# Four of ten tiles of a path's products are added by TensorE in PSUM, and W is turned in the first group

### What does this kernel compute?

```python
# x: 10000 x 512, edge_attr: 5000 x 512, path_indices: 64 x 3, segments of 32
x1 = x_nodes[src].reshape(-1, 16, 32)
x2 = x_edges.reshape(-1, 16, 32)
i1, i2, i3 = path_indices[:, 0], path_indices[:, 1], path_indices[:, 2]
contrib = path_coeffs[None, :, None] * x1[:, i1, :] * x2[:, i2, :]
edge_out = zeros.at[:, i3, :].add(contrib)            # 5000 edges x 512
out = zeros.at[dst].add(edge_out.reshape(-1, 512))    # sum over the edges of a node
x = layernorm(x + out)
# then: agg = segment_sum(x[src], dst); h = where(indeg > 0, agg, x) @ W.T + b;
# relu, batch norm over the nodes; x = layernorm(x + h)
```

### Which lines change?

VectorE still makes each product for all ten tiles, but adds it to the message rows for six tiles only (128 x 192). For the other four tiles TensorE adds the product: a matmul with the identity, 128 columns, accumulates it into four PSUM banks held open for the group, at an address that TensorE's own registers give. The ring has six products instead of four, and VectorE waits every second product until TensorE is done with the slot. At the start of a group four small matmuls with zero operands open the banks, at its end four close them; ScalarE then copies the four tiles to the message rows. The tile sums of the group before are spread by program order: one behind every fourth path, from the twelfth on. W is turned inside the first group's path, into other banks, and kept in SBUF as well, for the later subtraction. GpSimd and ScalarE zero six tiles of a group instead of ten.

```diff
--- before.py
+++ after.py
@@ -101,10 +101,13 @@
         x_edge = [arena[:, (2 + k) * GW:(3 + k) * GW] for k in range(2)]
         msg = [arena[:, (4 + k) * GW:(5 + k) * GW] for k in range(2)]
         msg_tiles = arena[:, 4 * GW:6 * GW]
+        RING = 6
+        PT = 4
+        VT = GT - PT
         w_at = 6 * GW + 16
         prod_at = w_at + KD * D
-        prod = [arena[:, prod_at + k * GT * EXT:prod_at + (k + 1) * GT * EXT] for k in range(4)]
-        coef_at = prod_at + 4 * GT * EXT
+        prod = [arena[:, prod_at + k * GT * EXT:prod_at + (k + 1) * GT * EXT] for k in range(RING)]
+        coef_at = prod_at + RING * GT * EXT
...
@@ -117,8 +120,8 @@
         scr_b = arena[:, 3 * (QB - 1):4 * (QB - 1)]
         dst_at = coef_at + 5 * NPATH + 4
         dst_b = arena[:, dst_at:dst_at + QB]
-        apart = arena[:, dst_at + QB + 1:dst_at + QB + 1 + BATCH * P]
-        assert dst_at + QB + 1 + BATCH * P <= NT * D
+        assert dst_at + QB <= NT * D
+        w_kept = arena[:, w_at:w_at + KD * D].rearrange("p (k q) -> p k q", k=KD)
         wload = arena[:, w_at:w_at + KD * D].rearrange("p (c i) -> p c i", c=KD)
         assert 5 * GW + QB <= w_at
...
+        apart = xT[:].rearrange("p k c q -> p (k c q)")[:, 0:BATCH * P]
...
@@ -185,9 +189,10 @@
 
         p_t = [bank("p_t0"), bank("p_t1")]
         p_z = [bank("p_z0"), bank("p_z1")]
-        p_sum = [bank("p_sum0"), bank("p_sum1")]
-        p_misc = bank("p_misc")
-        p_tab = bank("p_tab")
+        p_big = es.enter_context(nc.psum_tensor("p_big", [P, 4 * D], F32))
+        p_sum = [p_big[:, 0:D], p_big[:, D:2 * D]]
+        p_misc = p_big[:, 2 * D:3 * D]
+        p_tab = p_big[:, 3 * D:4 * D]
         H = D // 2
         halves = [slice(0, H), slice(H, D)]
 
@@ -196,7 +201,7 @@
             return (p_t + p_z)[2 * (j % 2) + h][:, 0:H]
 
         p_out = p_t + p_z + p_sum
-        p_w = [p_misc, p_tab] + p_sum
+        p_w = p_t + p_z
         sum_total = p_misc[:, 0:KD]
         turned = WT[:, 1, P:2 * P]
         scale_shift = WT[:, 0, 16 * KD:18 * KD].rearrange("p (k c) -> p k c", c=KD)
...
                     pool.wait_ge(S["sum_done"], 2 * ENDS[g - 2])
-                pool.memset(msg[g % 2][:, 0:SIZES[g] * D], 0.0).then_inc(S["group_zeroed"], 1)
+                pool.memset(msg[g % 2][:, 0:VT * D], 0.0).then_inc(S["group_zeroed"], 1)
...
@@ -574,19 +579,56 @@
                     pe.matmul(p_edge(j, h), ident0[:], ring[:, j % 4, halves[h]], start=True, stop=False)
                 same_products(t, j, 0, rows)
 
+            def tile_sum(t):
+                at = (t - t // GT * GT) * D
+                if t % GT >= VT:
+                    pe.wait_ge(S["big_out"], PT * (t // GT) + t % GT - VT + 1)
+                sum_tile(t, t, [msg[t // GT % 2][:, at + h * H:at + h * H + H] for h in range(2)], t // 4)
+
+            zero_l = ident0[0:1, 0:P // 2].bitcast(BF16)
+            zero_r = ident0[0:1, 0:P].bitcast(BF16).unsqueeze(1).broadcast_to([1, 2, 2 * P])
+
+            def open_or_close(first):
+                for b in range(4):
+                    mm = pe.matmul(p_big[:, b * D:(b + 1) * D], zero_l, zero_r, start=first, stop=not first)
+                return mm
+
+            pe.wait_ge(S["cols_ready"], 4)
+            pe.wait_ge(S["path_ready"], 1)
+
+            def turn_w(k):
+                pe.wait_ge(S["w_loaded"], 16)
+                for c in range(KD):
+                    mm = pe.transpose(p_w[k][:, c * P:(c + 1) * P], wload[:, c, k * P:(k + 1) * P], ident[:])
+                mm.then_inc(S["wt_psum"], 1)
+
+            words = [pe.alloc_register(f"peword{w}") for w in range(NPATH // 2)]
+            pe.load(words, path_w)
+            word = {}
             for g in range(NG):
-                if g == 1:
-                    pe.wait_ge(S["w_loaded"], 16)
-                    pe.wait_ge(S["cols_ready"], 4)
-                    for k in range(KD):
-                        for c in range(KD):
-                            mm = pe.transpose(p_w[k][:, c * P:(c + 1) * P], wload[:, c, k * P:(k + 1) * P], ident[:])
-                        mm.then_inc(S["wt_psum"], 1)
-                for t in range(STARTS[g], ENDS[g]):
-                    at = (t - STARTS[g]) * D
-                    sum_tile(t, t, [msg[g % 2][:, at + h * H:at + h * H + H] for h in range(2)], t // 4)
+                if g:
+                    pe.wait_ge(S["big_out"], PT * g)
+                open_or_close(True)
+                for n in range(NPATH):
+                    if n % 2 == 0:
+                        word[0] = pe.snap(words[n // 2], min_val=0, max_val=EXT * SEGS ** 6 - 1)
+                    to = pe.snap((word[0] >> (4 * (3 * (n % 2) + 2) - 2)) & ((SEGS - 1) * PT * EXT), min_val=0,
+                                 max_val=(SEGS - 1) * PT * EXT)
+                    pe.wait_ge(S["path_step"], 2 * NPATH * g + max(2 * n, 1))
+                    pe.matmul(p_big[:, bass.ds(to, PT * EXT)], ident[:], prod[(NPATH * g + n) % RING][:, VT * EXT:GT * EXT],
+                              start=False, stop=False).then_inc(S["added"], 1)
+                    if not g and n % 8 == 7 and n >= 32:
+                        turn_w((n - 32) // 8)
+                    if g and n % 4 == 3 and n < 4 * GT + 8 and n > 8:
+                        if n == 11:
+                            pe.wait_ge(S["w_kept"], KD)
+                        tile_sum((g - 1) * GT + (n - 8) // 4)
+                if g == NG - 1:
+                    tile_sum(STARTS[g])
+                open_or_close(False).then_inc(S["big_closed"], 1)
+            for t in range(STARTS[-1] + 1, ET):
+                tile_sum(t)
             pe.wait_ge(S["table_float"], 1)
-            pe.wait_ge(S["W_lo_ready"], KD)
             pe.transpose(p_tab[:, 0:NT], tab_rows, ident[0:NT, 0:NT]).then_inc(S["table_sum"], 1)
 
 
...
         @block.scalar
         def _(act):
             act.wait_ge(S["consts"], 6)
-            act.activation(msg[0].rearrange("p (a q) -> p a q", q=P), ones[:].unsqueeze(1).broadcast_to([P, GT * KD, P]),
+            act.activation(msg[0][:, 0:VT * D].rearrange("p (a q) -> p a q", q=P), ones[:].unsqueeze(1).broadcast_to([P, VT * KD, P]),
                            ACT.Copy, scale=0.0).then_inc(S["first_group_zeroed"], 1)
...
@@ -740,13 +782,25 @@
                 for q in range(STARTS[g] // BATCH, ENDS[g] // BATCH):
                     same16_batch(q)
                 same_matrix(STARTS[g], STARTS[g], 0)
-                if g == 1:
+                if g == 0:
                     for k in range(KD):
                         act.wait_ge(S["wt_psum"], k + 1)
                         act.copy(W_hi[:, k, :], p_w[k][:]).then_inc(S["wt_ready"], 1)
+                    for k in range(KD):
+                        act.copy(w_kept[:, k, :], p_w[k][:]).then_inc(S["w_kept"], 1)
+                if g < NG - 1:
+                    act.wait_ge(S["big_closed"], g + 1)
+                for c in range(PT if g < NG - 1 else 0):
+                    act.copy(msg[g % 2][:, (VT + c) * D:(VT + c + 1) * D].rearrange("p (r s) -> p r s", s=EXT),
+                             p_big[:].rearrange("p (r t s) -> p r t s", t=PT, s=EXT)[:, :, c, :]).then_inc(S["big_out"], 1)
                 act.wait_ge(S["path_done"], ENDS[g])
                 for t in range(STARTS[g], ENDS[g]):
                     at = (t - STARTS[g]) * D
+                    c = t - STARTS[g] - 1
+                    if g == NG - 1 and 0 <= c < PT:
+                        act.wait_ge(S["big_closed"], NG)
+                        act.copy(msg[g % 2][:, (VT + c) * D:(VT + c + 1) * D].rearrange("p (r s) -> p r s", s=EXT),
+                                 p_big[:].rearrange("p (r t s) -> p r t s", t=PT, s=EXT)[:, :, c, :]).then_inc(S["big_out"], 1)
                     if t:
                         carry(t, t, 0, [msg[g % 2][0:1, at + h * H:at + h * H + H] for h in range(2)])
                     if t > STARTS[g]:
@@ -956,18 +1010,20 @@
                     dve.wait_ge(S["group_zeroed"], g)
 
                 def product(n):
+                    if n % 2 == 0 and NPATH * g + n >= RING:
+                        dve.wait_ge(S["added"], NPATH * g + n - RING + 2)
                     if n % 2 == 0:
                         word[0] = dve.snap(words[n // 2], min_val=0, max_val=EXT * SEGS ** 6 - 1)
                     src, edge, to_seg[n] = (segment(word[0], n, r) for r in range(3))
                     dve.scalar_tensor_tensor(
-                        prod[n % 4].rearrange("p (t s) -> p t s", s=EXT)[:, 0:size, :], part(x_src[k], src, size),
+                        prod[(NPATH * g + n) % RING].rearrange("p (t s) -> p t s", s=EXT)[:, 0:size, :], part(x_src[k], src, size),
                         coef[:, n:n + 1], part(x_edge[k], edge, size), ALU.mult, ALU.mult).then_inc(S["path_step"], 1)
 
                 def add(n):
 
-                    to = part(msg[k], to_seg[n], size)
+                    to = part(msg[k], to_seg[n], VT)
```

(8 more changed lines are left out.)

### What did one profiled run look like?

One profiled execution on the slowest core, in us unless ns is written; L12 is line 12 of the kernel. 1 busy time (PEld: TensorE's weight loads), 2 busy tenths in 40 slices (PEclk: granted clock), 3 DMA queues, 4 the chain that ended last, 5 costly groups with the idle time before them and its releaser, 6 DMA issues.

```text
span 845.7 us, 14306 instructions
## 1 busy us (share of the span) xinstructions
PE 599.4 (71%) x2215; PEld 379.2 (45%) x2215; DVE 718.1 (85%) x1745; ACT 441.9 (52%) x976; POOL 372.4 (44%) x373
## 2 busy tenths in 40 slices
PE   0000733605407398889998999997799999999996
PEld 0000522404305276667776777775465533333331
DVE  2899999999991379889999999998588769889887
ACT  2300441423504466667776677766488625555555
POOL 6787786785202222322222322221456373454540
PEclk9999975966857699999999999999799999999998
DMA  7930862942704566667666766773799779999995
GB/s 249 379 109 10 278 212 55 298 147 78 236 1 144 173 227 227 219 232 246 242 243 235 238 243 243 247 239 108 251 275 288 249 233 322 309 313 305 309 313 201
DMA packets 97879, 188.64 MB, mean 223 GB/s; under 512 B 19096, under 2 KB 19302, under 8 KB 97450
## 3 DMA queue, kind: packets, MB, share of 16 engines
q1 hardware_dynamic: 60714, 112.15, 38.4%
q0 software_dynamic: 25856, 55.58, 22.2%
q10 hardware_dynamic: 11264, 20.49, 6.4%
HBM read 129.16 MB, written 83.78 MB: 252 GB/s over the span
## 4 chain that ended last, share of the span: by engine, by line
DVE 29%; issue 22%; DMA 16%; PE 13%; DVEq 12%; ACT 6%; POOL 1%; SPq 1%; ACTq 1%; POOLq 0%
DVE stat L997 9%; DVEq L962 7%; DMA ring<-sum,node_row 6%; DVE arena L962 5%; DMA ring<-in_x 4%; DVE acc L1055 4%; PE p_tab L634 3%; DVEq L970 3%; ACT sq L792 3%; DMA ring<-z_d,cols_i 3%; DVE arena L970 2%; DVE arena L1124 2%; PE p_t L564 2%; DMA sum<-ring 2%; PE p_z L564 2%
## 5 line engine op out<-in xcount | busy, mean ns | idle before, releaser
L450 POOL DMA_INDIRECT ring<-sum,node_row x79 | 83.5, 1057 | 216.4 <-DMA ring<-in_x 198.7
L962 DVE SCALAR_TENSOR_TENSOR arena<-arena 128x320 f32 x256 | 140.3, 549 | 9.2 <-DMA arena<-in_x,src_i 4.7
L970 DVE TENSOR_TENSOR arena<-arena 128x320 f32 x256 | 124.6, 487 | 3.2 <-DVE arena L970 1.9
L615 PE MATMUL p_z<-W_hi,x_hi 128*128 128x512 f32 (+1 forms) x316 | 123.9, 392 | 0.0
L616 PE MATMUL p_z<-W_lo,x_hi 128*128 128x512 f32 (+1 forms) x316 | 123.8, 392 | 0.0
L450 POOL DMA_INDIRECT arena<-sum,node_row x79 | 79.2, 1003 | 83.5 <-DVE arena L1124 52.2
L788 ACT ACTIVATE stdv<-mv,epsc 128x1 f32<-128x1 f32 (+1 forms) x158 | 46.5, 294 | 131.6 <-DVE mv L1001 131.3
L612 PE MATMUL p_z<-W_hi,x_lo 128*128 128x512 f32 (+1 forms) x316 | 92.9, 416 | 22.7 <-DVE x_lo L1020 17.8
L564 PE MATMUL p_t<-arena,same 128*128 128x256 f32 x80 | 24.6, 436 | 118.2 <-ACT arena L707 89.1
L612 PEld LDWEIGHTS p_z<-W_hi,x_lo 128*128 128x128 f32 (+1 forms) x316 | 53.4, 188 | 45.4 <-issue 38.0
L564 PEld LDWEIGHTS p_t<-arena,same 128*128 128x128 f32 x80 | 16.9, 217 | 122.3 <-issue 90.2
(11 more groups left out here) (177 smaller groups left out, 1347.4 us busy)
## 6 DMA issues: line engine op xcount, KB each, us to landing
ring<-in_x SPq DMA_DIRECT2D x78, 256.0 KB, 2.7
x_d<-ring SPq DMA_DIRECT2D x78, 256.0 KB, 2.7
z_d<-arena SPq DMA_DIRECT2D x78, 256.0 KB, 2.0
ring<-x_d SPq DMA_DIRECT2D x78, 256.0 KB, 4.7
sum<-ring SPq DMA_DIRECT2D x60, 256.0 KB, 4.1
out<-xT ACTq DMA_DIRECT2D x26, 256.0 KB, 4.8
out<-WT ACTq DMA_DIRECT2D x26, 256.0 KB, 4.7
out<-acc ACTq DMA_DIRECT2D x26, 256.0 KB, 4.3
```

Source lines behind the costliest of these rows:

```text
L450: pool.indirect_dma_start(dest, None, table, bass.IndirectOffsetOnAxis(index[0:rows, at:at + 1], 0), **bounds).then_inc(done, 16)
L615: pe.matmul(p_z[k][0:rows, :], x1_hi[:, k, c, 0:rows], W_hi[:, c, :], start=False, stop=False)
L962: dve.scalar_tensor_tensor(prod[n % 4].rearrange("p (t s) -> p t s", s=EXT)[:, 0:size, :], part(x_src[k], src, size), coef[:, n:n + 1], pa ...
L970: dve.tensor_tensor(to, to, prod[n % 4].rearrange("p (t s) -> p t s", s=EXT)[:, 0:size, :], ALU.add).then_inc(S["path_step"], 1)
```

### How long did it take before?

| | before |
|---|---|
| time, median of 3 | 847.95 us (841.15 to 848.55) |
| profiled execution: time, span | 847.49 us, 845.7 us |
| VectorE busy | 718.1 us (85%) |
| TensorE busy | 599.4 us (71%) |
| ScalarE busy | 441.9 us (52%) |
| first product starts, last add starts | 24.4 us, 257.1 us |
| first gather of the node stage starts | 284.38 us |

### What was expected?

VectorE was taken to bound the path stage, with the pair soon bound by its sequencer. From 848 us, minus 18 for the shorter add and plus 5 for the borders gave 835 us, range 818 to 853.

### What happened to the run time?

New time over old: 0.9923, so faster.

| | before | after |
|---|---|---|
| median of 20 runs each | 847.63 us (841.15 to 851.97) | 839.34 us (835.13 to 846.45) |
| ratio after to before | | 0.9923, 95% interval 0.9902 to 0.9944 |
| profiled execution: time, span | 847.49, 845.7 us | 846.45, 844.5 us |
| last add of the path starts | 257.1 us | 249.2 us |
| first gather of the node stage starts | 284.4 us | 280.4 us |

The medians lie 8.3 us apart; the ratio puts the gain at 6.5 us, 4.7 to 8.3. The profiled execution of after is the longest of its twenty, so its stages are compared here, and its end is not.

A forecast was written before the change was run, and what follows sets the result against it.

The forecast's parts named there:

- The saving on the path: Path stage, product and add on VectorE: the shorter add is worth 35 us, about half arriving, minus 18 us.
- the half: Path stage, each pair: VectorE's sequencer soon bounds it, leaving 0.07 us a pair, the new ring wait included.
- The borders: Three borders between groups: closing, copying, opening take 5 to 6 us each; some 1.7 us each left uncovered, 5 us together.
- Turning W: Inside the first group's path: turning W leaves nothing critical; no time was added for it.
- Behind the path: After the path: the last group's copies add about 1 us; a warm TensorE may return as much.
- a warm TensorE: Behind the path: TensorE, kept warm by its adds, may return about 1 us.
- The other side: Path stage: sequencer already sets pair, add saves nothing, wait costs 5 us, borders 5 us: 858 us; slower by over 1%: 0.18.

### Why was the prediction right, and where it missed?

The kernel got faster by 6.5 us by the ratio (8.3 by the medians); 13 us were forecast, 835 us against 839.34, well inside 818 to 853. The direction was right and the gain was half of the forecast: a gain of over 1% had been given the best chance, 0.56, and the measured one, 0.8% by the ratio, is one within 1%, which had 0.26.

**The main cause.** VectorE's add is 0.135 us shorter (487 to 352 ns), but each add and each product takes its address from registers that VectorE's sequencer works out first. The pair of product and add went from 0.870 to 0.808 us, so 15.9 us of 35 arrive. Of these, 7.6 us go again at three borders between groups, where ScalarE copies four tiles out of PSUM before TensorE may open its banks for the next group, and 3.9 us behind the path. That the sequencer takes the rest of the saving is shown by three runs of the kernel before with the add changed: over six tiles, with nothing added on TensorE, the pair takes 0.80 us; over three tiles 0.78 us although the add is another 0.10 us shorter; and over six tiles at a fixed segment, without the add's register operations, 0.73 us. That the copies make the waits at the borders is shown too: with them left out of the changed kernel, and TensorE's adds, closing and opening left in, VectorE's wait for TensorE fell from 7.6 to 0.8 us and the last add started at 242.1 us in place of 249.2.

The Trainium skill, "Advanced Engine Details and Errata", section "Sequencer Loop", says that an engine's sequencer reads its instructions one after another, puts those for the engine into a queue, executes control instructions itself, and can read and queue other engine instructions meanwhile. How much of the register operations shows in the pair is read from the traces: with the short add 0.07 us, 0.80 against 0.73 us without three of them.

**The saving on the path: right in kind, and the size in part by luck.** It was put at half of 35 us, 18; it measured 15.9. That the pair would soon be bound by its sequencer held. But the half was worked out from nothing: the register operations were added up to 0.34 us a pair, and no floor of the pair was drawn from that. The chain of waits, in which the instructions had only 32% before, was read as a sign that the sequencer weighed more already. It did not: 0.73 us, the pair without the add's register operations, and the 0.135 us of the longer add make the 0.87 us of before. With the sequencer setting the pair the instructions still have 28%.

**The borders: mechanism right, size too small.** Five us together were forecast: 5 to 6 us of work at each, five of them covered by six products in a ring of buffers, 1.7 us left. Those terms leave 1 us at most, not 1.7. It measured 7.6: 3.5, 2.1 and 2.0. At the second border the work took 5.8 us and the ring covered 4.5, both near the forecast; VectorE began the new group 0.9 us after the closing began, and the 1.7 us until TensorE had made its first two adds came on top, as VectorE waits for two slots of the ring at once: 5.8 - 0.9 - 4.5 + 1.7 makes the 2.1 us. That wait for a second slot had no term. The clock had none either: TensorE was at 0.50 at all three borders, closing and opening took 1.9 us each, and in a run in which the clock rose at about that time closing took 1.2 us. How much of the borders is the clock was not tried.

**Turning W: missed by a little.** It was to leave nothing critical. At the first border its last 1.1 us on TensorE stand ahead of the closing, and its four copies hold back the tiles' copies by 0.6 us. The work took 6.5 us there, and the wait was 1.4 us longer than at the second.

**Behind the path: this step failed.** One us was forecast for the last group's copies, and a warm TensorE was to return it. Instead the stretch from the last add to the first gather of the node stage grew from 27.3 to 31.2 us, 3.9 us. It was not the copies: in the changed kernel without the copies at the borders it was 31.2 us, and without any copy 31.7. By program order TensorE multiplies the first tile's gathered rows (1.9 us) and closes the banks (1.9 us) only behind the last adds, and so begins the second tile 5.6 us behind the last add in place of 2.9. And it was not warm: the granted clock fell to 0.50 at about 243.8 us, when TensorE had made only its adds for 5 us, busy for 2.9 of 5.2 us, and stayed there until 259. Before, it was low for only some 5 us behind the last add. In a run in which it was back earlier (0.87 on the mean behind the last add, 0.55 in the changed kernel) the stretch was 28.4 us. What makes it come back early or late was not tried, and the same stretch varies from 26.4 to 29.3 us among the four kernels without TensorE's adds, so the share of each of the two stays open.

**The sum.** 15.9 saved, 7.6 and 3.9 given back, makes 4.4 us; the first gather of the node stage starts 4.0 us earlier. That lies just below the interval of 4.7 to 8.3 us that the runs give. The profiled execution of after is 7 us longer than the median of its kernel, so it does not show where the median gains the rest.

**The other side** (858 us, by a sequencer that sets the pair already, at 0.87 us) was off: the sequencer's floor is at 0.80. TensorE's adds fitted beside VectorE, as forecast: with the border copies out, VectorE waited for them 0.8 us in all.

### What carries over to other kernels?

When an engine's instructions take their addresses from registers, look for the time that the register operations set before shortening an instruction: here the pair fell to 0.80 us, and an add shorter by another 0.10 us took it only to 0.78. The share of the instructions in the chain of waits did not tell which of the two set the pair; a run with the register operations left out did. Work that is moved into an accumulator of another engine brought a hand-over with it here, close, copy, open; what the ring does not cover of it comes back at each border, and a wait for two slots at once is part of it. And look at who is next: here waits of VectorE for GpSimd appeared, 6 us with 1.7 us more of zeroing a group, and 18 and 29 us in the kernels whose pair took 0.78 and 0.73 us.

### What was not expected of the hardware?

TensorE's clock fell while it was working. From 238.6 to 243.8 us the changed kernel made only its adds on TensorE, busy for 56% of the time, at 0.98; then the clock went to 0.50. It did so some 7 to 9 us ahead of each of the three borders too: it was at 0.50 from about 70, 128 and 186 us on. The adds still came at VectorE's pace until 249 us. From there to 259 us TensorE worked without a gap, tile sums and closing, at 0.50 all the way: 10 us at 1.2 GHz.

The time from the first to the last gather of the second edge sum, whose code is the same, was 76.6, 77.0, 76.3 and 78.0 us in the four profiled kernels with TensorE's adds and 73.6, 75.9, 74.6 and 75.2 us in the four without. The difference of the means is 2.1 us; eight single executions don't prove it, and its cause stays open.
